# Attention layer of a graph network: the softmax denominators from a bf16 one-hot and edge weights in three bf16 parts

## The chip, the core and the metric

One core of one Trainium2 chip runs the whole kernel as one program. The metric is the device time of an execution in microseconds (us). A core has a TensorE (matrix products; in the profile PE, with its weight loads as PEld), a VectorE (DVE), a ScalarE (ACT), a GpSimd (POOL), a SyncE (SP) that issues transfers, and 16 DMA engines.

## The reference, cut to what matters

Two residual layers on a graph of 3125 nodes with 256 features and 53125 edges (50000 drawn, and one from each node to itself), sorted by target node. The first layer is two graph convolutions; the second, with which this document deals, is a pair of attention layers on the same input, of 4 heads of 64 and 8 heads of 32 columns. The kernel treats them as 16 heads of 32 columns.

```python
h = (x @ W).reshape(n_nodes, heads, out_ch)
alpha_s = jnp.einsum('nhc,hc->nh', h, a_src)
alpha_d = jnp.einsum('nhc,hc->nh', h, a_dst)
e = jax.nn.leaky_relu(alpha_s[src] + alpha_d[dst], negative_slope=0.2)
m = jax.ops.segment_max(e, dst, num_segments=n_nodes)
ex = jnp.exp(e - m[dst])
denom = jax.ops.segment_sum(ex, dst, num_segments=n_nodes)
a = ex / (denom[dst] + 1e-16)
msg = h[src] * a[:, :, None]
out = jax.ops.segment_sum(msg, dst, num_segments=n_nodes)
```

The results of both are joined, pass an ELU, are multiplied by a 512 x 256 matrix and added to the input. (The reference adds a self edge for each node once more; the kernel takes it from the node's own row.)

## The kernel before, in words

Three stages run one after the other: the ordering of the edges and the two graph convolutions take up to about 850 us, the attention layer the rest. All names and lines below are of the attention layer.

**Chunks.** The nodes are cut into 25 blocks of 125, the edges into chunks of 2304 (128 partitions x 18 tiles), each of which belongs to one block. A chunk's 18 tiles are two halves of 9 (`HALF`). There is one step for each chunk k, 25 here: the first five are written out, a loop of five steps follows, and the last five are written out again. `u` is the step's place among five.

**Data of a chunk.** GpSimd gathers the source nodes' rows (512 values and 16 scores) into `ring`, nine indirect transfers for each half (L1796); `ring` has five slots of a half, and a slot comes free when the denominators of its half are done (`f.used`, L1632). VectorE makes `hotb`, the one-hot of the edges' target nodes in bf16 (128 edges x 128 nodes for each tile, L1385), ScalarE casts it to `hot` in float32 (`hot_f32`, L1697). The weights of the edges, `ex` in float32 (128 x 18 x 16), are ScalarE's Exp (`edge_exp`, L1709) of `et`.

**A step on each engine, in program order.** Each engine has its own list, and waits on semaphores at the marked places; instructions of an engine run in order.

- VectorE (`gat_vector`): `weigh` multiplies the gathered rows by `ex`, first tiles 0 to 2, then 3 to 8 of the first half (L1494; it waits for `ex`); `result` of chunk k-2; `run_maxima` of chunk k+1 (waits for its rows; `ash` L1412, a scan L1415, `cpk` L1418); `read_den` of chunk k-1 copies the denominators from PSUM (L1500); `weigh` of the second half; `carry` of k+1 (L1423, L1424, writes `cin`); `node_sums` of k-1; `whole_runs` of k+1 (writes `fl`, L1434); `node_rows` of k-1; `edge_hot` and `edge_flags` of k+2; `node_maxima` of k+1 (waits for to_nodes, writes `rb`); `elu`; `edge_weights` of k+1 (waits for to_edges, writes `et`).
- TensorE (`gat_tensor`): sums of tiles 0 to 2 (`sums`, L1623: float32 one-hot by 512 weighed columns, into PSUM); `turn_last` of k+1 (L1590, waits for `cpk`); sums 3 to 7; `turn_back` of k+1 (L1596, waits for `cin`); sum 8; `denominators` of the first half (L1630: float32 one-hot by 16 columns of `ex`, nine products into 16 columns of PSUM); then, for the second half, sums with three groups of `to_nodes` of k+1 between them (L1604, float32 one-hot by 17 columns of `fl`), `out_turn` (L1637), sums, `to_edges` of k+1 (L1615, 54 bf16 products of 32 columns), a sum, `out_project` (L1644), a sum, `turn_hot` 0 of k+2 (L1583, six bf16 transposes of `hotb`), a sum, `turn_hot` 1, `denominators` of the second half, `turn_hot` 2.
- ScalarE (`gat_scalar`): `last_out` of k+1 (L1701, `cpT`), `out_parts` of k-1, `state_exp` and `edge_exp` of k+1, then three `hot_out` of k+2 (L1690, each copies six turned one-hots from PSUM), and `hot_f32` of k+2 (two casts, L1697).

`turn_hot` m waits until the copy before it has emptied its PSUM bank. So while VectorE weighs chunk k, ScalarE is at the end of its list of step k-1, with the copies and casts for chunk k+1.

```python
def hot_f32(act, it, u):
    for g in range(2):
        q = 2 * u + g
        act.wait_ge(s_hb, it * 2 * UNROLL + q + 1)
        act.copy(hot[:, q % SLOTS], hotb[:, q % SLOTS, :, 0:BP]).then_inc(f.hot, 1)
```

Of the kernel before, what the change touches and what calls it, by code (L numbers as in the profile page):

```python
# [15 lines left out]
BF16 = mybir.dt.bfloat16  # L16
I32 = mybir.dt.int32
ALU = mybir.AluOpType
ACT = mybir.ActivationFunctionType
AX = mybir.AxisListType  # L20
# [4 lines left out]
BP = 125  # L25
BLOCKS = N // BP
P = 128
TILES = 18
HALF = TILES // 2
CAP = P * TILES  # L30
UNROLL = 5
SLOTS = 5
# [6 lines left out]
HEADS = 2 * D // HW  # L39
# [55 lines left out]
def gnn(nc, x, src, dst, gw1, gb1, gw2, gb2, gamma, beta, aw1, as1, ad1, ab1, aw2, as2, ad2, ab2,  # L95
        wu, bu, out):
    ctx = ExitStack()
    with ctx:
# [3 lines left out]
        def sem(name):  # L102
            return ctx.enter_context(nc.semaphore(name))
# [31 lines left out]
        pb = [ctx.enter_context(nc.psum_tensor(f"bank{i}", [P, 512], F32)) for i in range(8)]  # L135
# [1149 lines left out]
        def sc(name, shape, dt=F32):  # L1285
            return phase_c.enter_context(nc.sbuf_tensor(name, shape, dt))
        with phase_c:
# [3 lines left out]
            hot = sc("hot", [P, SLOTS, HALF, BP])  # L1291
# [3 lines left out]
            hotb = sc("hotb", [P, SLOTS, HALF, P], BF16)  # L1295
# [26 lines left out]
            rb = sc("rb", [P, 3, 2 * HEADS], BF16)  # L1322
            et = sc("et", [P, TILES, HEADS])
            ex = sc("ex", [P, UNROLL, TILES, HEADS])
            ab5 = sc("ab5", [P, UNROLL, 2, HEADS])
            den = sc("den", [P, HEADS])
            dsum = sc("dsum", [P, HEADS])
# [11 lines left out]
            s_dc = sem("s_dc")  # L1339
            s_nf = sem("s_nf")  # L1340
            NUMB = [0, 1, 0, 1, 2]
# [15 lines left out]
            s_et = sem("s_et")  # L1357
            s_ex = sem("s_ex")
            s_ms = sem("s_ms")
            s_xr = sem("s_xr")  # L1360
            s_xt = sem("s_xt2")
            s_ng = sem("s_ng")
# [123 lines left out]
            def weigh(dve, k, u, g):  # L1486


                dve.wait_ge(s_ex, k + 1)
                rows = ring[:, (2 * u + g) % SLOTS].rearrange("p (j n) -> p j n", j=HALF)  # L1490
                for a, z in ((0, 3), (3, HALF)) if g == 0 else ((0, HALF),):
                    v = rows[:, a:z, 0:2 * D].rearrange("p j (h c) -> p j h c", h=HEADS)
                    w = ex[:, u, g * HALF + a:g * HALF + z].unsqueeze(3).to_broadcast([P, z - a, HEADS, HW])
                    dve.tensor_tensor(v, v, w, ALU.mult).then_inc(s_ms, 1)  # L1494

            def read_den(dve, k):

                b = slice(0, BP)
                dve.wait_ge(f.used, k * 2 + 2 + SLOTS)
                dve.tensor_copy(dsum[b], pb[3][b, 0:HEADS]).then_inc(s_dc, 1)  # L1500
                dve.wait_ge(s_dc, k + 2)

            def node_sums(dve, ch, k, u):
# [31 lines left out]
            def at(it, u, d):  # L1535

                return it + (u + d) // UNROLL, (u + d) % UNROLL

            def gat_vector(dve, ch, it, u, first=0, last=0):


                k = it * UNROLL + u
                weigh(dve, k, u, 0)
                if first < 1:
                    result(dve, k - 2, (u - 2) % UNROLL)
                if last < 2:
                    run_maxima(dve, ch, *at(it, u, 1))
                if first < 2:
                    read_den(dve, k - 1)
                weigh(dve, k, u, 1)  # L1550
                if last < 2:
                    carry(dve, ch, k + 1)
                if first < 2:
                    node_sums(dve, ch, k - 1, (u - 1) % UNROLL)
                if last < 2:
                    whole_runs(dve, ch, k + 1)
                if first < 2:
                    node_rows(dve, ch, k - 1, (u - 1) % UNROLL)
                if last == 0:
                    edge_hot(dve, ch, *at(it, u, 2))  # L1560
                    edge_flags(dve, ch)
                if last < 2:
                    node_maxima(dve, ch, k + 1, (u + 1) % UNROLL)
                if first < 2:
                    elu(dve, k - 1)
                if last < 2:
                    edge_weights(dve, ch, k + 1)
# [58 lines left out]
            def denominators(pe, k, u, g):  # L1626
                if g == 0:
                    pe.wait_ge(s_dc, k + 1)
                for j in range(HALF):
                    last = pe.matmul(pb[3][0:BP, 0:HEADS], hot[:, (2 * u + g) % SLOTS, j], ex[:, u, g * HALF + j],  # L1630
                                     start=(g == 0 and j == 0), stop=(g == 1 and j == HALF - 1))
                last.then_inc(f.used, 1)  # L1632

# [54 lines left out]
            def hot_out(act, k, m):  # L1688
                act.wait_ge(s_ot, 3 * k + m + 1)
                act.copy(hotT[:, 6 * m:6 * m + 6], pb4b[:, 0:6 * P].rearrange("p (j n) -> p j n", j=6)  # L1690
                         ).then_inc(s_oc, 1)
# [7 lines that stand above are left out]
            def last_out(act, k):  # L1699
                act.wait_ge(s_tp, k + 1)  # L1700
                act.copy(cpT[:].rearrange("p i n -> p (i n)"), pb[5][0:HEADS, 0:3 * P]).then_inc(s_tc, 1)  # L1701

            def state_exp(act, k, u):
                act.wait_ge(s_df, k + 1)
                act.activation(ab5[0:BP, u], dif[0:BP], ACT.Exp).then_inc(s_ab, 1)

            def edge_exp(act, k, u):
                act.wait_ge(s_et, k + 2)
                act.activation(ex[:, u], et[:], ACT.Exp).then_inc(s_ex, 1)  # L1709

            def out_parts(act, k):

                act.wait_ge(s_xt, k + 1)
                for c in range(4):
                    x_c = pb[7][:, c * BP:(c + 1) * BP]
                    last = act.activation(neg[:, c], x_c, ACT.Relu, bias=nabT[:, c:c + 1], scale=-1.0)  # L1716
                last.then_inc(s_ng, 1)
                for c in range(4):
                    act.activation(pos[:, c], pb[7][:, c * BP:(c + 1) * BP], ACT.Relu, bias=abT[:, c:c + 1])
                act.wait_ge(s_ng, k + 1)  # L1720
                act.activation(neg[:], neg[:], ACT.Exp, scale=-1.0).then_inc(s_el, 1)

            def gat_scalar(act, it, u, first=0, last=0):
                k = it * UNROLL + u
                nxt = at(it, u, 1)
                if last < 2:
                    last_out(act, k + 1)
                if first < 2:
                    out_parts(act, k - 1)
                if last < 2:  # L1730
                    state_exp(act, k + 1, nxt[1])
                    edge_exp(act, k + 1, nxt[1])
                if last == 0:
                    for m in range(3):
                        hot_out(act, k + 2, m)
                    hot_f32(act, *at(it, u, 2))
# [184 lines left out]
```

## Time and profile before

| what | value |
|---|---|
| median of 3 runs | 1738.25 us (1729.7 to 1742.03) |
| the profiled execution | 1733.38 us |
| its span, first to last instruction | 1731.6 us |
| mean granted TensorE clock of the span | 0.92 |
| attention layer, first to last Exp of the edge weights (24 steps) | 914.47 to 1687.75 us |

The profile is of one execution. Times in it are microseconds from the first instruction, durations of one instruction nanoseconds where a mean is given. A float32 product leaves two records. A bracket at the end of a row of the timeline is the engine's idle time ahead of it, with what released it. The granted clock is the share of TensorE's 2.4 GHz that it was given; its two levels are 1.00 (2.4 GHz) and 0.50 (1.2 GHz). A row of the windows has the stretch, its length, the busy time of PE, PEld, DVE, ACT and POOL with the number of instructions, the granted clock, the DMA engines' share and GB/s.

### The profile page before, as it was taken

How to read it: one execution, taken by the hardware profiler on the slowest of the kernel's cores; microseconds unless marked ns; L12 is line 12 of the kernel's file. 1: busy time of each engine (PE TensorE's matmuls, PEld its weight loads, DVE VectorE, ACT ScalarE, POOL GpSimd, SP SyncE). 2: the span in 40 equal slices, each digit the busy share in tenths (PEclk: the TensorE clock that was granted, in tenths of full speed). 3: DMA queues.
4: the chain of work that ended last, by engine and by line, in shares of the span. 5: the costliest groups of instructions: out<-in, count | busy, mean ns of one | idle time of the engine just before them, and what ended most of it. 6: DMA issues, size and time to landing. Idle time of an engine off the chain costs nothing.

```text
span 1731.6 us, 35656 instructions
## 1 busy us (share of the span) xinstructions
PE 1495.6 (86%) x12040; PEld 1096.2 (63%) x12040; DVE 1269.2 (73%) x2773; ACT 512.0 (30%) x1220; POOL 707.3 (41%) x777
## 2 busy tenths in 40 slices
PE   3907999999939999999328999999999999999996
PEld 2805888888838777777225666656556566566564
DVE  7658867776736777777317878878877888888874
ACT  1623443344324333333112123122212313223221
POOL 1025322332200000000076785775785677786820
PEclk9957999999969999999758999988998999999998
DMA  7000000000150111111184565664565566575631
GB/s 158 2 3 5 19 21 20 17 17 18 28 128 27 43 49 40 43 46 41 44 241 131 161 193 152 173 189 127 150 196 158 142 178 178 151 197 162 180 84 29
DMA packets 110269, 170.63 MB, mean 99 GB/s; under 512 B 54526, under 2 KB 73839, under 8 KB 110015
## 3 DMA queue, kind: packets, MB, share of 16 engines
q0 software_dynamic: 36000, 121.68, 24.9%
q1 hardware_dynamic: 74152, 47.44, 11.5%
q8 instruction: 67, 1.10, 0.3%
q14 instruction: 50, 0.41, 0.1%
HBM read 150.29 MB, written 19.21 MB: 98 GB/s over the span
## 4 chain that ended last, share of the span: by engine, by line
PE 23%; issue 9%; POOL 7%; DVE 7%; DMA 3%; ACT 1%; SPq 0%; DVEq 0%; POOLq 0%; ACTq 0%
PE bank L1623 12%; POOL ring L1796 7%; PE bank L1604 5%; PE bank L1630 3%; DMA ring<-table,idx 2%; DVE ring L1494 2%; PE bank L1615 1%; PE bank L1644 1%; DVE pre L1415 1%; PE bank L1637 1%; PE bank L1583 0%; DVE ash L1412 0%; DMA side_c<-side 0%; DVE car L1423 0%; DVE et L1474 0%
## 5 line engine op out<-in xcount | busy, mean ns | idle before, releaser
L1796 POOL DMA_INDIRECT ring<-table,idx x450 | 571.1, 1269 | 230.9 <-issue 140.9
L1623 PE MATMUL bank<-ring,hot 128*125 128x512 f32 x900 | 474.6, 650 | 4.7 <-issue 4.7
L1494 DVE TENSOR_TENSOR ring<-ring,ex 128x1536 f32<-128x1536 f32 (+2 forms) x75 | 249.6, 3356 | 19.5 <-ACT ex L1709 11.7
L823 PE MATMUL bank<-g_one,adj 125*128 125x257 bf16 x1875 | 246.3, 273 | 0.0
L1623 PEld LDWEIGHTS bank<-ring,hot 128*125 128x125 f32 x900 | 163.1, 201 | 122.0 <-issue 119.4
L823 PE MATMUL bank<-g_two,adj 125*128 125x257 bf16 x1875 | 237.2, 273 | 0.0
L808 ACT CAST adj<-bank 128x504 bf16<-128x504 f32 (+1 forms) x364 | 191.0, 535 | 76.1 <-PE bank L798 69.7
L823 PEld LDWEIGHTS bank<-g_two,adj 125*128 125x128 bf16 x1875 | 175.9, 98 | 21.2
L823 PEld LDWEIGHTS bank<-g_one,adj 125*128 125x128 bf16 x1875 | 172.1, 98 | 19.2
L798 PE MATMUL bank<-oh_d,oh_q 128*128 128x126 bf16 x1300 | 133.0, 220 | 26.4 <-DVE oh_d L186 25.6
L1812 POOL MEMSET endc<- 128x18 f32 x1 | 0.1, 114 | 381.0 <-POOLq L1259 381.0
L1716 ACT ACTIVATE neg<-bank,nabT 128x125 f32<-128x125 f32 x100 | 28.3, 366 | 410.9 <-PE bank L1637 410.9
L1604 PEld LDWEIGHTS bank<-fl,hot 128*125 128x125 f32 x900 | 121.3, 206 | 43.3 <-issue 43.3
L798 PEld LDWEIGHTS bank<-oh_d,oh_q 128*128 128x128 bf16 x1300 | 101.9, 100 | 39.4 <-DVE oh_d L186 27.7
L1604 PE MATMUL bank<-fl,hot 128*125 128x17 f32 x900 | 113.4, 267 | 1.9 <-DVE fl L1434 1.9
L186 DVE TENSOR_TENSOR oh_q<-iota_b,slots 128x3200 bf16<-128x3200 bf16 x52 | 94.7, 1821 | 27.3 <-PEq L1194 19.2
L1630 PEld LDWEIGHTS bank<-ex,hot 128*125 128x125 f32 x900 | 104.7, 189 | 13.0 <-issue 13.0
L880 POOL CAST src_v<-src_w 128x18 f32<-128x18 int32 x29 | 33.2, 1144 | 192.1 <-DMA cut<-steps_d 192.1
L1630 PE MATMUL bank<-ex,hot 128*125 128x16 f32 x900 | 103.5, 257 | 0.0
L186 DVE TENSOR_TENSOR oh_d<-iota_b,slots 128x3150 bf16<-128x3150 bf16 x52 | 94.5, 1818 | 0.0
L1690 ACT COPY hotT<-bank 128x768 bf16<-128x768 bf16 x75 | 59.9, 799 | 99.8 <-PE bank L1583 99.8
L1583 PEld LDWEIGHTS bank<-iden_b,hotb 128*128 128x128 bf16 x450 | 30.6, 104 | 61.0 <-issue 27.3
(287 smaller groups left out, 1980.3 us busy)
## 6 DMA issues: line engine op xcount, KB each, us to landing
self_h<-table SPq DMA_DIRECT2D x29, 257.8 KB
ring<-table,idx POOLq DMA_INDIRECT x450, 4.0
table<-row SPq DMA_DIRECT2D x25, 257.8 KB
parts_d<-stage SPq DMA_DIRECT2D x25, 188.0 KB
g_two<-parts_d SPq DMA_DIRECT2D x5, 842.2 KB
side_c<-side SPq DMA_DIRECT2D x29, 132.8 KB
xrow<-in_x_dram SPq DMA_DIRECT2D x27, 125.0 KB
side<-rowS SPq DMA_DIRECT2D x25, 132.8 KB
```

What stands on the lines that cost most here:

```text
L186: return dve.tensor_tensor(to.rearrange("p i (n t) -> p i n t", t=2), iota.unsqueeze(1).to_broadcast([p, count, width // 2, 2]), values.un ...
L798: last = pe.matmul(group_bank(k, g)[:, i * DW:(i + 1) * DW], oh_q[:, k.slot(1, 2), s], oh_d[:, k.slot(1, 2), s], start=True, stop=True)
L808: act.copy(adj[:, k.slot(1, 2), GROUPS[g][0]:GROUPS[g][0] + m, 0:DW], group_bank(k, g)[:, 0:m * DW].rearrange("p (i n) -> p i n", i=m)).th ...
L823: last = pe.matmul(bank[:, 0:w], adj[0:BP, k.slot(0, 2), s], G[g][:, s, lo:lo + w], start=(s == 0 and i == 0), stop=(s == NS - 1 and i == 2))
L880: ch.step(pool.tensor_copy(src_v[:], src_w[:, i]))
L1494: dve.tensor_tensor(v, v, w, ALU.mult).then_inc(s_ms, 1)
L1583: last = pe.transpose(pb4b[:, (j % 6) * P:(j % 6 + 1) * P], hotb[:, (2 * u + g) % SLOTS, j % HALF], iden_b[:])
L1604: last = pe.matmul(pb[5][0:BP, 400:401 + HEADS], hot[:, (2 * u + j // HALF) % SLOTS, j % HALF], fl[:, j], start=(j == 0), stop=(j == TILES ...
L1623: pe.matmul(pb[NUMB[u]][0:BP, :], hot[:, q, j], ring[:, q, j * ROW3:j * ROW3 + 2 * D], start=a, stop=z)
L1630: last = pe.matmul(pb[3][0:BP, 0:HEADS], hot[:, (2 * u + g) % SLOTS, j], ex[:, u, g * HALF + j], start=(g == 0 and j == 0), stop=(g == 1 a ...
L1690: act.copy(hotT[:, 6 * m:6 * m + 6], pb4b[:, 0:6 * P].rearrange("p (j n) -> p j n", j=6)).then_inc(s_oc, 1)
L1796: pool.indirect_dma_start(ring[:, q % SLOTS, j * ROW3:(j + 1) * ROW3], None, table3, bass.IndirectOffsetOnAxis(idx[:, u, t:t + 1], 0)).the ...
```

## The change

The denominators no longer multiply the float32 one-hot by the float32 weights. The weights are split into three bf16 parts, which lie side by side: the first part is the weight rounded to bf16, the second what that leaves, rounded again, the third what that leaves. `denominators` multiplies the bf16 one-hot `hotb` (all 128 columns) by 48 columns, and `read_den` adds the three results where it copied one. Seven pieces change:

- `edge_exp` (ScalarE): after the Exp, a copy of `ex` to the first part.
- `weigh` (VectorE): after tiles 0 to 2 of the first half a subtraction of 288 elements, which waits for that copy; after tiles 3 to 8 a second one, which waits for the second part and writes the third.
- `second_part` (ScalarE), new, at the head of `gat_scalar`: a copy of the remainder to the second part, which waits for the first subtraction.
- `denominators` (TensorE): bf16 operands, 48 columns, and a wait for the third part ahead of the first half.
- `read_den` (VectorE): a sum over the three parts.
- two buffers, `exb` (three places, taken by `NUMB[u]`, that is 0, 1, 0, 1, 2 for the five steps) and `exr`, and four semaphores.

```diff
@@ weigh
                     dve.tensor_tensor(v, v, w, ALU.mult).then_inc(s_ms, 1)
+                    if g == 0 and a == 0:
+                        dve.wait_ge(s_x0, k + 1)
+                        dve.tensor_tensor(exr[:], ex[:, u], exb[:, NUMB[u], :, 0], ALU.subtract).then_inc(s_x1, 1)
+                    elif g == 0:
+                        dve.wait_ge(s_x2, k + 1)
+                        dve.tensor_tensor(exb[:, NUMB[u], :, 2], exr[:], exb[:, NUMB[u], :, 1],
+                                          ALU.subtract).then_inc(s_x3, 1)
@@ read_den
-                dve.tensor_copy(dsum[b], pb[3][b, 0:HEADS]).then_inc(s_dc, 1)
+                dve.tensor_reduce(dsum[b], pb[3][b, 0:3 * HEADS].rearrange("p (i h) -> p h i", i=3),
+                                  AX.X, ALU.add).then_inc(s_dc, 1)
@@ denominators
                     pe.wait_ge(s_dc, k + 1)
+                    pe.wait_ge(s_x3, k + 1)
                 for j in range(HALF):
-                    last = pe.matmul(pb[3][0:BP, 0:HEADS], hot[:, (2 * u + g) % SLOTS, j], ex[:, u, g * HALF + j],
+                    last = pe.matmul(pb[3][:, 0:3 * HEADS], hotb[:, (2 * u + g) % SLOTS, j],
+                                     exb[:, NUMB[u], g * HALF + j].rearrange("p i h -> p (i h)"),
                                      start=(g == 0 and j == 0), stop=(g == 1 and j == HALF - 1))
@@ edge_exp
                 act.activation(ex[:, u], et[:], ACT.Exp).then_inc(s_ex, 1)
+                act.wait_ge(s_ex, k + 1)
+                act.copy(exb[:, NUMB[u], :, 0], ex[:, u]).then_inc(s_x0, 1)
+
+            def second_part(act, k, u):
+                act.wait_ge(s_x1, k + 1)
+                act.copy(exb[:, NUMB[u], :, 1], exr[:]).then_inc(s_x2, 1)
@@ gat_scalar
                 nxt = at(it, u, 1)
+                second_part(act, k, u)
                 if last < 2:
```

## Rows read from the trace of the kernel before

**Rows 1.** The page, busy time of the engines over the whole span.
```profile
PE 1495.6 (86%) x12040; PEld 1096.2 (63%) x12040; DVE 1269.2 (73%) x2773; ACT 512.0 (30%) x1220; POOL 707.3 (41%) x777
```
**Rows 2.** Windows: all 24 steps, and one step at full clock.
```profile
914.47:1687.75 773.28, 736.23 (x4669) 470.22 (x4670) 626.91 (x1437) 193.07 (x399) 533.47 (x411) 0.94 0.58 161
...
1372.41:1402.23 29.82, 28.98 (x198) 18.80 (x197) 26.80 (x61) 8.15 (x17) 22.15 (x18) 1.00 0.62 174
```
**Rows 3.** Chain of waits in the full-clock step: start, us, what.
```profile
1372.41 0.45 ACT ex L1709
...
1385.09 0.29 DVE cin L1424
...
1386.77 1.87 PE bank L1630 x18
...
1390.45 1.22 PE bank L1604 x12
```
**Rows 4.** Waits over the 24 steps: us in total, times, longest.
```profile
DVE ash L1412 <- DMA ring<-table,idx: 19.0, 6, 3.3
...
PE bank L1590 <- DVE cpk L1418: 15.6, 6, 2.7
...
DVE ring L1494 <- issue: 7.0, 2, 3.6
```
**Rows 5.** Groups by line and form, attention layer: count, busy us, mean ns, idle before.
```profile
L1630 PE MATMUL bank<-ex,hot 128*125 128x16 f32 x900 | 103.5, 257 | 0.0
...
L1615 PE MATMUL bank<-rb,hotT 125*128 125x32 bf16 x1350 | 37.9, 177 | 5.4 <-DVE rb L1463 4.9
L1615 PEld LDWEIGHTS bank<-rb,hotT 125*128 125x128 bf16 x1350 | 36.2, 96 | 24.3 <-issue 18.8 <-DVE rb L1463 5.6
...
L1434 DVE TENSOR_TENSOR fl<-pre,lastf 128x288 f32<-128x288 f32 x25 | 16.3, 652 | 0.0
...
L1432 DVE TENSOR_TENSOR pre<-pre,tmp 128x288 f32<-128x288 f32 x25 | 11.4, 458 | 0.9
...
L1709 ACT ACTIVATE ex<-et 128x288 f32<-128x288 f32 x25 | 11.1, 443 | 76.9 <-DVE et L1484 76.9
...
L1484 DVE TENSOR_SCALAR et<-et 128x288 f32<-128x288 f32 x25 | 8.3, 331 | 0.9
...
L1500 DVE COPY dsum<-bank 125x16 f32<-125x16 f32 x25 | 4.3, 172 | 3.2 <-PE bank L1630 3.2
```
**Rows 6.** Timeline of VectorE in the full-clock step.
```profile
1372.88 5.03 DVE L1494 TENSOR_TENSOR ring<-ring,ex 128x1536 f32<-128x1536 f32 x2 [0.51 <-ACT ex L1709]
...
1379.46 0.17 DVE L1418 COPY cpk<-pre 128x16 f32<-128x16 f32 x1
...
1388.99 0.66 DVE L1434 TENSOR_TENSOR fl<-pre,lastf 128x288 f32<-128x288 f32 x1
```
**Rows 7.** Timeline of ScalarE in the same step, after its Exp at 1372.41.
```profile
1375.55 0.80 ACT L1690 COPY hotT<-bank 128x768 bf16<-128x768 bf16 x1 [0.60 <-PE bank L1583]
1377.82 0.80 ACT L1690 COPY hotT<-bank 128x768 bf16<-128x768 bf16 x1 [1.47 <-PE bank L1583]
1378.52 2.16 ACT L1697 CAST hot<-hotb 128x1125 f32<-128x1125 bf16 x2
```
**Rows 8.** Chain of waits through a gather, after the Exp at 1436.39.
```profile
1439.51 1.94 PE bank L1630 x18
...
1469.56 5.75 DMA ring<-table,idx
```
**Rows 9.** Windows: the six steps with a gather wait, the dearest and the sum.
```profile
1132.72:1170.40 37.68, 34.01 (x198) 21.64 (x197) 26.36 (x61) 8.15 (x18) 27.53 (x21) 0.86 0.63 174
...
sum 210.20, PE 191.25 PEld 121.44 DVE 158.84 ACT 48.90 POOL 164.49; mean PE 31.87 PEld 20.24 DVE 26.47 ACT 8.15 POOL 27.41
```
**Rows 10.** Windows around to_nodes of another step.
```profile
1189.97:1193.39 3.42, 3.42 (x28) 2.94 (x26) 3.07 (x16) 0.00 (x0) 2.58 (x3) 1.00 0.78 252
1193.39:1200.21 6.82, 6.82 (x23) 4.74 (x23) 2.08 (x10) 1.51 (x7) 5.22 (x6) 0.50 0.79 216
```

More of the change, by code:

```diff
@@ L1324, in gnn @@
             ex = sc("ex", [P, UNROLL, TILES, HEADS])
+            exb = sc("exb", [P, 3, TILES, 3, HEADS], BF16)
+            exr = sc("exr", [P, TILES, HEADS])
             ab5 = sc("ab5", [P, UNROLL, 2, HEADS])
@@ L1359, in gnn @@
             s_ms = sem("s_ms")
+            s_x0 = sem("s_x0")
+            s_x1 = sem("s_x1")
+            s_x2 = sem("s_x2")
+            s_x3 = sem("s_x3")
             s_xr = sem("s_xr")
```

## The prediction

> **What bounds the kernel now.** I read the page first: TensorE is busy 86% of the span [rows 1], but that is a mean over three stages, and the change touches only the attention layer, which runs from about 850 us to the end. So I cut that stage at its Exp instructions on ScalarE, one for each chunk of edges, and read the pieces as windows. The first Exp starts at 914.47, the last at 1687.75: 24 steps in 773.28 us, 32.2 us each. They are not alike. A step at the full granted clock, such as the one from 1372.41, takes 29.82 us [rows 2].
>
> In that step the chain of waits is a loop through three engines: the Exp of the edge weights; VectorE with two pieces of the weighing, the next chunk's maxima, the third piece and the carry, which ends with `cin`; TensorE with the turned carry, one sum, nine denominators, two sums and to_nodes; VectorE again, to_edges, VectorE, and the next Exp [rows 3]. The first nine denominators (18 records, 1.87 us) are on this loop. The second nine stand on TensorE between to_edges and the next `cin`, beside VectorE's part of the loop.
>
> What lengthens the other steps, from the waits: VectorE waits six times for gathered rows, 19.0 us; twice it has 3.5 us ahead of the weighing, which no wait explains, where an ordinary step has 0.51 [rows 6], so about 6 us in all [rows 4]. After 24 x 29.82 = 715.7, 19.0 and 6.0, 32.6 of the 773.28 us are left: the price of the low clock, 1.36 a step.
>
> **What the change takes from TensorE.** Nine float32 products are 18 records now, 1.87 us in the chain. The trace has no bf16 product of 48 columns. The nearest is to_edges, bf16 weights of 128 columns and 32 moving ones: 1350 records in 37.9 us of busy time, 28 ns each, which gives 9 x 28 = 0.25 us; from the other side, a whole weight load of 96 ns laid bare for each product gives 0.87 [rows 5]. I take 0.30, being nearer to to_edges: 1.57 us less for each block. Most of it has no effect, because of what is late next:
> - First block. In the full-clock step to_nodes begins at 1390.45 [rows 3]. Its operand `fl` is ready on VectorE at 1388.99 + 0.66 = 1389.65 [rows 6], 4.28 after `cin`, whatever TensorE does. So the loop gains 1390.45 - 1389.70 = 0.75 us, and TensorE waits out the other 0.8. With 0.87 for a block the gain is the same 0.75.
> - Second block. Its end lets TensorE turn the last six one-hots, which ScalarE copies out before it makes the float32 one-hots. But that turn also waits for ScalarE's second copy, which ends at 1375.55 + 0.80 = 1376.35 [rows 7]. So the third copy, at 1377.82 now, moves to about 1376.93: 0.89 earlier, not 1.57.
>
> **What it adds**, in time after the Exp's start:
> - The first bf16 copy on ScalarE: 288 elements, as many as the Exp, which takes 443 ns [rows 5]. It ends at about +0.92; VectorE asks for it after the first piece, at about +2.2. So it is hidden behind that piece; bare it would cost 0.44.
> - The remainder on VectorE, between the two pieces. Nearest row: the float32 tensor_tensor of 288 elements, 458 ns; below it a tensor_scalar at 331, above it one that writes with a stride, 652 [rows 5]. I take 0.46. The second piece is queued behind it; the pair ended at +5.50 [rows 6] and now ends at +5.96.
> - The second bf16 copy on ScalarE stands at the head of ScalarE's next step, in order behind the third copy and the two casts to float32. These start at 1378.52, +6.11, and take 2.16 [rows 7]; 0.89 earlier they end at +7.38. With 0.44 for the copy (estimates: 0.30 in proportion to the 768 elements in 0.80, and 0.80 itself) VectorE may go on at +7.85. It has stood there since +5.96: a stall of 1.89 us. Behind the waiting instruction are queued the result, the copies of the gathered rows, the scan, `cpk` (TensorE waits for it), the third piece and `cin`: the loop itself.
> - The third part on VectorE, 0.46, done at +8.31. It went on from +5.50 before, so all that is queued comes 2.81 later.
> - The sum over the three parts in place of the copy from PSUM: 48 elements where 16 took 172 ns [rows 5]. I take 0.05 more; bounds 0 and 0.28.
> - TensorE's new wait is over 8 us ahead of its use: nothing.
>
> A step at full clock: 29.82 + 2.81 + 0.05 - 0.75 = 31.93 us.
>
> **What goes with it.** From the end of the second denominators (1439.51 + 1.94 = 1441.45) to the landing of the last gathered row (1469.56 + 5.75 = 1475.31) 33.9 us pass [rows 8]. The slot came free 5.06 after an Exp and the rows were wanted 6.0 after the next, 30.8 us later, hence the waits of about 3.1. With the slot free at +3.4, the rows wanted at +8.8 and 31.93 between, there are 37.3 us: the 19.0 us of waiting go. At full clock the 24 steps then take 24 x 31.93 + 6.0 = 772.3, against 773.28. Before the clock is counted, the change is a draw.
>
> **The clock.** TensorE works some 3 us less in a step that is 2 us longer, and its idle time stands in few places: ahead of the turned `cpk`, ahead of the turned carry (about 0.9) and ahead of to_nodes (0.8). The first is the long one. In the six steps with a gather wait TensorE waited 15.6 us for `cpk` [rows 4], 2.6 each where `cpk` was 3.17 late, so it has 0.57 to spare; now `cpk` is 2.81 late and TensorE 0.89 early, which makes a gap of 3.1 in every step. These six steps thus show what such a gap, in the same place, does: they take 210.20 us, the dearest 37.68 with a granted clock of 0.86 [rows 9]. Without their 19.0 us and 6 x 29.82 = 178.9, 12.3 us are left, 2.05 a step for the low clock, against 1.36 over all steps. I take 2.05 for each of the 24, 49 us; bounds 0 and, as in the dearest, 37.68 - 3.2 - 29.82 = 4.7.
>
> 772.3 + 49 = 821.5, 48 us over 773.3. The tail turns no one-hots for a later chunk and so has no stall; I count it at nothing. The profiled execution took 1733.4 for its span of 1731.6; 48 more makes 1781.6. The median of the runs shown is 4.9 above that execution: forecast 1786 us.
>
> A rule of the Trainium skill gives another price for the clock, page "TensorE: Matmul & The Clock Gate", section "Why this matters for your kernels": the clock is lost by idle gaps between bursts of matmuls. By that rule only the gap at `cpk` counts, as in rival B, and the time is B's. The trace disagrees in one place: with TensorE busy for 3.42 of 3.42 us, in the thin to_nodes products, the clock went to 0.50 for the next 6.82 us [rows 10].
>
> **Rivals.**
> A. *ScalarE is early and the saving shows.* If the second copy were through when VectorE comes at +5.96, the stall is nought: 29.82 + 0.46 + 0.46 + 0.05 - 0.75 = 30.04 a step, 727 with those two holds. The gather then has 30.04 + 7.0 - 3.4 = 33.6 for its 33.9, about even. With half of the low clock's price of before, 16, that is 743: 30 faster, 1708. It decides at the start of the casts, which would have to be at +3.3, where the row shows +6.1. For it speaks only that ScalarE is busy for 193 of 773 us [rows 2]; against it, that ScalarE works in order and the copy stands last.
> B. *The clock is lost at the gap alone.* The sums after the gap recover it, and to_nodes, no longer behind thin denominators, keeps it. Five sums at half clock lose at most 1.7 us, of which the wait for the carry takes in 0.9: 0.8 in perhaps half of the steps, 10 us. 772.3 + 10 = 782, 9 over, 1747. For it: a step of 29.82 has the same to_nodes at full clock. Against it: there it has no gaps beside it.
> C. *Every step is as the dearest.* 24 x 4.7 = 113: 885, 112 over, 1850. Against it: the six show 2.05 in the mean [rows 9].
> D. *The products gain nothing*, at two weight loads of 96 ns each: 1.73 a block. The loop gains 0.14 for 0.75, and the stall is 0.7 longer: 24 x 1.3 = 31 more than forecast, 1817.
>
> **How the numbers follow.** A measurement of this kernel tells about 1% from no change, 17 us. Chances: forecast, with its own range 1757 to 1820, 0.55; A 0.10; B, with a part of to_nodes' price 1733 to 1757, 0.20; C 0.06; D 0.05; none of these 0.04, half below A's time and half above C's. The open durations (two subtractions, the copy, the sum) move 24 steps by -10 to +30. The range 1733 to 1822 leaves out A, C and the rest, 0.20. Slower by over 1%: 0.55 + 0.05 + 0.06 + 0.02, and the uppermost of B, 0.02, 0.70 in all. Within 1%: 0.18. Faster: 0.12.
>
> **What would show it.** Right: VectorE waits about 1.9 us for the second part in each step, 45 us in the waits; the wait for gathered rows is near nought; 25 x 18 denominators take about 0.3 us per nine; TensorE waits some 3 us for `cpk` and under 1 for `fl`; the granted clock between first and last Exp falls from 0.94 to about 0.90. Wrong in the first step: no such wait on VectorE. Wrong in the last: steps of 32 us at full clock, a clock of 0.94 or more, and a time near 1740.

## The result, and the profile after

The changed kernel takes 1776.18 us (median of 4 runs, 1762.94 to 1783.17), the kernel before on the same chip 1737.43 (median of 4 as well): 1.022 times as long, 95% interval 1.015 to 1.029. The forecast was 1786, slower.

The profiled execution after takes 1774.42 us, 41.0 more than that of before. The 24 steps between the first and the last Exp account for more than all of it: 818.36 us for 773.28 [rows 2], 45.1 more. What lies ahead of them is 1.3 shorter and what follows them 2.8 (1772.6 - 1731.52 = 41.1 us, before 43.9).

On the page, TensorE is now busy for less of a longer span (the row that answers to [rows 1]):

```profile
PE 1468.7 (83%) x11590; PEld 1034.8 (58%) x11590; DVE 1288.9 (73%) x2823; ACT 530.4 (30%) x1270; POOL 724.0 (41%) x777
```

The windows of the 24 steps, and of a cheap and a dear one among them (columns as in [rows 2]):

```profile
913.16:1731.52 818.36, 713.40 (x4246) 414.18 (x4247) 645.24 (x1485) 211.00 (x448) 550.79 (x412) 0.88 0.55 152
...
1215.50:1247.60 32.10, 27.91 (x180) 15.91 (x179) 27.33 (x63) 8.90 (x19) 23.37 (x18) 0.95 0.59 164
1281.25:1317.19 35.94, 31.88 (x180) 18.57 (x179) 27.14 (x63) 8.90 (x20) 26.48 (x20) 0.81 0.66 179
```

In these steps too TensorE does less (713 us busy for 736), and yet the granted clock is lower, 0.88 for 0.94. There are two kinds of step: twelve take 34.9 to 37.7 us, the other twelve 30.0 to 33.7. The cheap one shown has a clock of 0.95, the dear one of 0.81.

The waits over the 24 steps, where [rows 4] answers (engine, tile, line, what it waited for; us in total, times, longest; `to_nodes` is L1618 now, `turn_last` L1604):

```profile
PE bank L1604 <- DVE cpk L1424: 61.6, 22, 3.1
...
DVE exb L1506 <- ACT exb L1731: 41.0, 22, 2.0
...
PE bank L1618 <- DVE fl L1440: 11.2, 21, 1.0
DVE ring L1500 <- issue: 6.8, 2, 4.0
```

The wait for gathered rows is gone (19.0 us before). In its place VectorE waits for the second bf16 part in 22 steps, 1.9 each (called the stall below). TensorE waits some 3 us for `cpk` in nearly every step, and, which it did in none of the 24 steps before, for `fl` ahead of to_nodes.

The cheap step from 1215.50 on ScalarE, where [rows 7] answers: the Exp, the first bf16 copy, the third `hotT` copy, the casts and, last, the second bf16 copy:

```profile
1215.50 0.44 ACT L1725 ACTIVATE ex<-et 128x288 f32<-128x288 f32 x1 [2.69 <-DVE et L1490]
1215.97 0.43 ACT L1727 CAST exb<-ex 128x288 bf16<-128x288 f32 x1
...
1220.05 0.80 ACT L1706 COPY hotT<-bank 128x768 bf16<-128x768 bf16 x1 [0.60 <-PE bank L1597]
1220.75 2.16 ACT L1713 CAST hot<-hotb 128x1125 f32<-128x1125 bf16 x2
1222.81 0.43 ACT L1731 CAST exb<-exr 128x288 bf16<-128x288 f32 x1
```

And on VectorE, where [rows 6] answers: the first subtraction, the third part with the stall in its bracket, the sum over the parts:

```profile
1217.65 0.45 DVE L1503 TENSOR_TENSOR exr<-ex,exb 128x288 f32<-128x288 f32 x1
...
1223.28 0.46 DVE L1506 TENSOR_TENSOR exb<-exr,exb 128x288 bf16<-128x288 f32 x1 [1.91 <-ACT exb L1731]
...
1225.38 0.21 DVE L1513 TENSOR_REDUCE dsum<-bank 125x16 f32<-125x48 f32 x1
```

TensorE's nine products of the denominators in that step, with the sums behind them:

```profile
1233.04 0.39 PE L1645 MATMUL bank<-exb,hotb 128*128 128x48 bf16 x9
1233.27 1.96 PE L1637 MATMUL bank<-ring,hot 128*125 128x512 f32 x4
```

The row's 0.39 us reach from the first start to the last modelled end; the sums start 0.23 us after the products did. In [rows 3] nine took 1.87.

Where a dear step loses its time is seen on TensorE, in the timeline of the step from 1281.25 around to_nodes:

```profile
1298.93 1.96 PE L1637 MATMUL bank<-ring,hot 128*125 128x512 f32 x4
1301.34 1.46 PE L1618 MATMUL bank<-fl,hot 128*125 128x17 f32 x12 [0.45 <-DVE fl L1440]
1302.64 1.10 PE L1637 MATMUL bank<-ring,hot 128*125 128x512 f32 x2
1303.58 1.46 PE L1618 MATMUL bank<-fl,hot 128*125 128x17 f32 x12
1304.88 2.05 PE L1637 MATMUL bank<-ring,hot 128*125 128x512 f32 x2
1306.72 2.54 PE L1618 MATMUL bank<-fl,hot 128*125 128x17 f32 x12
```

The same sum takes 1.10 us and then 2.05, the same six products of to_nodes (12 records) 1.46 and then 2.54: the clock fell between the second group and the third. That step cut into stretches: the wait for `cpk`, the sums after it, to_nodes, and what follows:

```profile
1288.34:1291.29 2.95, 0.01 (x2) 0.04 (x2) 2.25 (x7) 0.60 (x2) 2.34 (x3) 0.97 0.68 186
1291.29:1300.89 9.60, 9.60 (x29) 4.00 (x29) 9.24 (x13) 0.47 (x1) 8.38 (x5) 0.83 0.55 112
1300.89:1304.88 3.99, 3.54 (x27) 3.09 (x27) 3.76 (x11) 0.00 (x0) 3.08 (x4) 0.98 0.88 259
1304.88:1313.38 8.50, 8.50 (x23) 5.20 (x24) 4.32 (x25) 2.77 (x10) 6.37 (x8) 0.50 0.83 247
```

The clock falls twice: after the wait for `cpk` (0.83 over the sums), and in to_nodes (0.50 for 8.50 us). The cheap step has the first fall too, with 0.82 over its sums, but not the second. So two places compete for the price of the clock, and the experiments are about which of them pays.

### The profile page after: what moved, and what is told of

Its sections match the earlier page's. It is cut to its first block, busy times and chain, and to the rows that moved or that the text cites. A ratio compares the mean times of both kernels' runs of the same rounds, so it can differ in the third digit from the quotient of the medians.

```text
span 1772.6 us, 34881 instructions
## 1 busy us (share of the span) xinstructions
PE 1468.7 (83%) x11590; PEld 1034.8 (58%) x11590; DVE 1288.9 (73%) x2823; ACT 530.4 (30%) x1270; POOL 724.0 (41%) x777
## 4 chain that ended last, share of the span: by engine, by line
PE 24%; DVE 12%; issue 9%; ACT 5%; POOL 1%; DMA 1%; SPq 0%; DVEq 0%; ACTq 0%; POOLq 0%
PE bank L1637 10%; PE bank L1618 7%; ACT hot L1713 3%; PE bank L1660 2%; PE bank L1629 2%; DVE ring L1500 2%; PE bank L1597 2%; ACT hotT L1706 1%; DVE pre L1421 1%; DVE acc L1527 1%; POOL ring L1819 1%; DVE acc L1525 1%; DVE fl L1440 1%; PE bank L1653 1%; DVE pre L1438 1%
## 5 line engine op out<-in xcount | busy, mean ns | idle before, releaser
L1819 POOL DMA_INDIRECT ring<-table,idx x450 | 588.7, 1308 | 254.2 <-issue 136.7
L1637 PE MATMUL bank<-ring,hot 128*125 128x512 f32 x900 | 504.7, 686 | 8.0 <-issue 7.1
L1637 PEld LDWEIGHTS bank<-ring,hot 128*125 128x125 f32 x900 | 173.9, 214 | 140.2 <-issue 135.1
L1618 PEld LDWEIGHTS bank<-fl,hot 128*125 128x125 f32 x900 | 131.9, 225 | 61.8 <-issue 61.8
L1618 PE MATMUL bank<-fl,hot 128*125 128x17 f32 x900 | 127.3, 284 | 13.1 <-DVE fl L1440 13.1
L1604 PE MATMUL bank<-ident,cpk 128*16 128x128 f32 x75 | 15.9, 333 | 86.2 <-DVE cpk L1424 86.2
L1597 PE MATMUL bank<-iden_b,hotb 128*128 128x128 bf16 x450 | 39.6, 227 | 44.0 <-ACT hotT L1706 20.0
```

Source lines behind the costliest of these rows:

```text
L1597: last = pe.transpose(pb4b[:, (j % 6) * P:(j % 6 + 1) * P], hotb[:, (2 * u + g) % SLOTS, j % HALF], iden_b[:])
L1618: last = pe.matmul(pb[5][0:BP, 400:401 + HEADS], hot[:, (2 * u + j // HALF) % SLOTS, j % HALF], fl[:, j], start=(j == 0), stop=(j == TILES ...
L1637: pe.matmul(pb[NUMB[u]][0:BP, :], hot[:, q, j], ring[:, q, j * ROW3:j * ROW3 + 2 * D], start=a, stop=z)
L1819: pool.indirect_dma_start(ring[:, q % SLOTS, j * ROW3:(j + 1) * ROW3], None, table3, bass.IndirectOffsetOnAxis(idx[:, u, t:t + 1], 0)).the ...
```

## The experiments

All are edits of the changed kernel unless said otherwise. The clock is told by one number for each of the two places. I cut every step at the start of TensorE's wait for `cpk`, at the end of the last work ahead of to_nodes, and at the next Exp, and summed the length x 2 x (1 - granted clock) of each of the 24 pieces: the us that the engine ran at 1.2 GHz *between cpk and to_nodes*, and *from to_nodes on*. The gap is TensorE's mean idle time ahead of to_nodes. The us of the second column are medians; the ratio is to the kernel before, run beside it on the same chip, with its 95% interval; the columns from the 24 steps on are of the one profiled execution. The kernels ran on several chips, on which the kernel before took 1731.92 to 1737.43 us, so I compare kernels of different chips by their ratios. On one chip each are e1, e2, e3 and f1; f2, b1, p1 and a1; b2, b3, b4 and r1.

| kernel | us (runs) | ratio | 24 steps, us | gap, us | half clock, cpk to to_nodes | half clock, from to_nodes |
|---|---|---|---|---|---|---|
| before | 1737.43 (4) | | 773.28 | 0.00 | 36 | 42 |
| after | 1776.18 (4) | 1.022 (1.015 to 1.029) | 818.36 | 0.47 | 66 | 115 |
| e1_second_early | 1784.63 (4) | 1.030 (1.026 to 1.033) | 828.38 | 0.86 | 0 | 229 |
| e2_second_before_casts | 1781.37 (4) | 1.027 (1.021 to 1.032) | 825.57 | 0.86 | 1 | 228 |
| e3_one_cast_ahead | 1750.40 (10) | 1.007 (1.004 to 1.011) | 792.34 | 0.56 | 40 | 99 |
| f1_fill_cpk | 1791.35 (4) | 1.034 (1.030 to 1.038) | 834.69 | 0.86 | 0 | 147 |
| f2_fill_nodes | 1753.05 (10) | 1.011 (1.007 to 1.015) | 788.35 | 0.12 | 54 | 48 |
| b1_early_fill_nodes | 1725.97 (10) | 0.994 (0.990 to 0.998) | 767.89 | 0.13 | 34 | 21 |
| p1_products_alone | 1755.36 (10) | 1.011 (1.007 to 1.015) | 800.59 | 0.82 | 7 | 183 |
| a1_parts_alone | 1805.41 (4) | 1.038 (1.029 to 1.047) | 851.00 | 0.00 | 68 | 71 |
| b2_two_groups | 1712.87 (4) | 0.987 (0.984 to 0.991) | 758.29 | 0.06 | 46 | 0 |
| b3_three_groups | 1718.46 (10) | 0.993 (0.990 to 0.997) | 764.77 | 0.06 | 45 | 14 |
| b4_two_groups_no_shift | 1738.98 (10) | 1.002 (0.998 to 1.006) | 786.76 | 0.73 | 21 | 107 |
| r1_before_two_groups | 1725.43 (10) | 0.993 (0.990 to 0.997) | 779.03 | 0.00 | 30 | 32 |

### Take the stall away: e1, e2, e3

ScalarE makes the second part earlier: between the first and the second `hotT` copy (e1), after the third and ahead of the casts (e2), or between the two casts (e3). The call at the head of the step goes.

```diff
@@ gat_scalar, e1
-                second_part(act, k, u)
...
-                    for m in range(3):
-                        hot_out(act, k + 2, m)
+                    hot_out(act, k + 2, 0)
+                if last < 2:
+                    second_part(act, k + 1, nxt[1])
+                if last == 0:
+                    hot_out(act, k + 2, 1)
+                    hot_out(act, k + 2, 2)
@@ gat_scalar, e3
+                    hot_f32(act, *at(it, u, 2), gs=(0,))
+                if last < 2:
+                    second_part(act, k + 1, nxt[1])
+                if last == 0:
+                    hot_f32(act, *at(it, u, 2), gs=(1,))
```

> The second bf16 copy on ScalarE is moved ahead: between the first and the second copy of turned one-hots, where ScalarE was idle for 0.6 us and the remainder is ready. My theory: the changed kernel's loss is VectorE's wait for that copy (1.9 us a step, 41.0 us in the waits) with what it pulls down of the clock. Then the wait goes to nought, a step at full clock takes about 32.1 - 1.9 = 30.2, the gathered rows come about in time, and the kernel takes 1700 to 1725 us, faster than the one before the change. Rival: VectorE's 0.9 us of added work and the idle TensorE are what costs, and the wait is in slack; then it stays above 1750.

> The second bf16 copy stands behind all three copies of one-hots, but ahead of the two casts to float32. By my theory only the casts (2.16 us) make it late: it would end at about +5.75 after the Exp, VectorE asks at +5.96, so the time is within 6 us of the version with the copy moved further ahead, and the casts, 0.4 later, cost nothing. Rival: the third copy of one-hots, which waits for TensorE, is late as well where the clock is low; then half of the gain is missing and waits of 1 us and more remain in many steps.

> The second bf16 copy stands between the two casts: half of what makes it late. If the loss goes with the length of the wait, the wait is 0.85 instead of 1.9 us a step, a step takes about 31.0 at full clock, and the kernel about 1738 us, half way between the changed kernel and the version without the wait. If the loss is a matter of the clock alone, which falls or does not, the time is near one of the two ends.

I expected the time to fall with the stall, to 1700 to 1725 us; in e1 and e2 it didn't. VectorE no longer waits for the second part there at all, and both kernels are at least as slow as the changed one. e1's step from 1496.73, its part up to to_nodes, the second and third group of to_nodes, and the whole, as windows:

```profile
1496.73:1514.90 18.17, 14.54 (x69) 6.57 (x68) 17.27 (x24) 6.23 (x9) 12.41 (x6) 1.00 0.37 91
...
1517.35:1523.95 6.60, 6.60 (x27) 5.56 (x26) 2.82 (x16) 0.00 (x0) 5.08 (x5) 0.50 0.74 232
...
1496.73:1531.38 34.65, 31.01 (x180) 18.88 (x179) 27.04 (x63) 9.01 (x20) 24.45 (x18) 0.85 0.55 156
```

Up to to_nodes the step is at full clock; the wait for `cpk` has shrunk with the stall (18.6 us in 20 steps, 61.6 in the changed kernel). Then the clock falls in to_nodes, and it does so in 21 of e1's 24 steps, which take 32.7 to 36.0 us. In these 21 steps TensorE waits for `fl`, 1.0 us each:

```profile
PE bank L1618 <- DVE fl L1440: 20.7, 21, 1.0
```

What the stall gave back, to_nodes took. e3 is the exception: with half of the stall left (18.1 us in 21 steps) it takes 1750, 1.5% less than the changed kernel, and neither half way (1738) nor at one of the ends. In eight of its steps the wait for `fl` is only 0.3 us, to_nodes keeps its clock, and the step takes 31.2 to 31.3; of nine steps in which that wait is 1.0, eight lose the clock and take 33.8 to 37.0. My theory that the stall on VectorE alone makes the kernel slower had fallen; what was left was the clock, and the question at which gap.

### Fill one gap or the other: f1, f2, b1

Useless bf16 products of 224 columns, into a free part of a PSUM bank, keep TensorE busy: 22 of them ahead of `turn_last` (f1), 6 ahead of to_nodes (f2), 8 there together with e1's edit (b1). They are work added to the kernel.

```diff
+            def fill(pe, u, n):
+                rows = hotb[:, (2 * u + 1) % SLOTS].rearrange("p j n -> p (j n)")
+                for _ in range(n):
+                    pe.matmul(pb[6][:, 288:512], iden_b[:], rows[:, 0:224], start=True, stop=True)
@@ gat_tensor, f1: if last < 2, ahead of turn_last
+                fill(pe, u, 22)
@@ gat_tensor, f2: after the sum ahead of the first group of to_nodes (b1: 8)
+                    if i == 0:
+                        fill(pe, u, 6)
```

> The changed kernel with its wait, and with 22 bf16 products of 224 columns, of no use, on TensorE in the 2.9 us gap ahead of the turned cpk. Theory of the prediction: that gap brings the clock down and the low clock costs some 45 us over the 24 steps; then the granted clock goes to 0.93 or more and the time to 1735 to 1750. Rival: after the gap TensorE has time to spare before the carry, the falls there cost little, and the price is paid at to_nodes, where TensorE is on the loop; then the clock rises to about 0.91 and the time stays at 1760 to 1775. If the products run into the wait for cpk they cost up to 0.5 us a step.

> The changed kernel, with six bf16 products of 224 columns, of no use, on TensorE where it waits for fl ahead of the first to_nodes group (0.5 us a step there). New theory, after the copy was moved ahead and the time rose: what costs is the clock at to_nodes, where TensorE is on the loop and where the shorter denominators have left an idle gap. Then dense work in that gap keeps the clock: most steps near 32.1 us, granted clock 0.93 or more, 1735 to 1750 us. Rival: the gap there has nothing to do with it; then the six products cost up to 0.3 a step where the clock is low, and the time is 1770 to 1785.

> The second copy moved ahead (no wait on VectorE) and eight such products in the gap ahead of to_nodes, which is 1.0 us there. New theory: both prices are paid off, the loop's 30.2 us and the clock; 24 steps take about 735 us, the kernel 1690 to 1710. Rival: without the wait on VectorE something else sets the step at 34.7 (gather, or TensorE's work), as all steps were alike at 34.2 to 36; then the time stays above 1760 and the granted clock rises alone.

f1 has no fall left between `cpk` and to_nodes, and is slower than either theory had it (1735 to 1750, or 1760 to 1775). One of its cheap steps, the first group of to_nodes in it, and the part of a dear step from to_nodes on:

```profile
1118.21:1150.32 32.11, 28.37 (x202) 17.45 (x201) 27.34 (x63) 8.90 (x20) 22.91 (x17) 1.00 0.55 149
...
1138.35 1.45 PE L1618 MATMUL bank<-fl,hot 128*125 128x17 f32 x12 [0.98 <-DVE fl L1440]
...
1238.65:1254.71 16.06, 16.06 (x111) 11.63 (x112) 9.78 (x40) 2.78 (x11) 10.34 (x10) 0.68 0.75 223
```

32.11 us at 1.00, where the changed kernel takes 32.10 at 0.95: in such a step the fall after the wait for `cpk` costs nothing. The sums run slower, but end where TensorE would wait for `fl` anyway: it does so for 0.40 us in the changed kernel's step at 1235.63, for 0.98 in both of f1's steps. f1 is even slower as a whole: it comes to that wait early in 21 steps, and is longer at half clock from to_nodes on (147 us for 115). The wait does not bring the fall every time: in 8 of these 21 steps, as in the cheap one shown, the clock stays up. What decides between them stays open.

f2 fills the other gap, and about half of the loss comes back: 1.1% over the kernel before for 2.2%, with intervals that only touch (1753 us, where 1735 to 1750 was expected). Its stall is still there, yet the half clock from to_nodes on drops from 115 to 48 us (in its fastest execution, which is the profiled one):

```profile
DVE exb L1506 <- ACT exb L1738: 40.1, 22, 2.1
...
PE bank L1618 <- DVE fl L1440: 2.9, 8, 0.4
```

b1, without the stall and with the gap filled, takes 1725.97, by the ratios 2.7% less than the changed kernel, with 8 useless products a step more. (I expected 1690 to 1710; VectorE waits 21.1 us for gathered rows in b1, in 8 steps.) Now the stall shows: with the gap open its removal brings nothing (e1, e2), with the gap filled 27 us of the median on the same chip (f2 to b1). The two causes are not a sum: each covers the other.

### One part of the change alone: p1, a1

p1 keeps the bf16 products and the first copy; the second and third part are set to nought once, so the two subtractions and the second copy are left out of the computation, and the denominators are those of the weights rounded to bf16. a1 makes all the parts and takes the denominators from float32 operands as before; the parts are unused.

```diff
@@ p1, weigh: both subtractions and their waits go; denominators, gat_scalar
-                    pe.wait_ge(s_x3, k + 1)
+                    pe.wait_ge(s_x0, k + 1)
...
-                second_part(act, k, u)
@@ a1, denominators (read_den copies 16 columns again)
+                    last = pe.matmul(pb[3][0:BP, 0:HEADS], hot[:, (2 * u + g) % SLOTS, j], ex[:, u, g * HALF + j],
```

> The bf16 products and the first bf16 copy alone; the second and third part of the weights are left out (set to nought once), and with them both subtractions, the second copy and VectorE's waits. The denominators are those of the weights rounded to bf16. By the prediction's sum a step takes 29.1 us and the rows come 1 to 2 us late now and then: 1700 to 1715. By the new theory the products bring the gap ahead of to_nodes, and the clock falls there in most steps, as with the copy moved ahead: 33 to 35 us a step, 1750 to 1785, so that the products alone make the kernel slower.

> The split alone: both copies, both subtractions and the waits stay, the denominators are the float32 products of before (the parts are made and not used). The second copy comes 0.9 later than in the changed kernel, the wait is 2.8 us a step, and nothing is saved on TensorE's side of the loop: 29.8 + 3.7 = 33.5 a step at full clock. By the sum 1800 to 1830. By the new theory there is no gap ahead of to_nodes, and the clock falls there as often as before the change or less: 33.5 to 34 a step, 1790 to 1805.

p1 says most: apart from the first copy and the sum over 48 columns it only has less work than the kernel before, and it is 1.1% slower. Its step at full clock takes 28.97 us for 29.82, as much faster as the products promise. But TensorE now comes to to_nodes ahead of `fl`, in 20 steps by 1.0 us:

```profile
PE bank L1611 <- DVE fl L1440: 19.8, 20, 1.0
```

and most of its steps take 34.0 at a clock of 0.85. a1, with the float32 denominators, has no such gap; it pays for the split alone, with a stall of 2.5 us in the mean:

```profile
DVE exb L1506 <- ACT exb L1729: 60.0, 24, 2.8
```

24 steps in 851.00. The bf16 products then take 32.6 us off (818.36): they do gain where the split's stall already costs more. Why a1 has 71 us at half clock from to_nodes on, without a gap there, no run told; the kernel before has 42 there, without a gap as well, and in [rows 10] its clock falls behind 3.42 us in which TensorE does to_nodes and a sum without a pause. So the gap is not the only thing behind which it falls.

### Real work into the gap: b2, b3, b4, r1

If the gap ahead of to_nodes is the cause, a real sum moved into it should do what f2's useless products did. b3 is e2 with one sum moved ahead of to_nodes. b4 is e2 with to_nodes in two groups of nine instead of three of six. b2 has both. r1 is the kernel before with b4's grouping.

```diff
@@ gat_tensor, b2
-                sums(pe, u, 1, range(0, 1))
-                for i in range(3):
-                    sums(pe, u, 1, range(i + 1, i + 2))
-                    if last < 2:
-                        to_nodes(pe, *nxt, range(i * (TILES // 3), (i + 1) * (TILES // 3)))
+                sums(pe, u, 1, range(0, 3))
+                if last < 2:
+                    to_nodes(pe, *nxt, range(0, HALF))
+                sums(pe, u, 1, range(3, 3 + 2))
+                if last < 2:
+                    to_nodes(pe, *nxt, range(HALF, TILES))
@@ gat_tensor, b3: sums 0 and 1 first, and in the loop
-                    sums(pe, u, 1, range(i + 1, i + 2))
+                    sums(pe, u, 1, range(i + 2, i + 3))
```

> Edit to the changed kernel: the second part is cast on ScalarE after the third hotT copy and ahead of the hot casts (as in e2_second_before_casts), the third sum of the second block is issued ahead of to_nodes, into the wait for fl, and to_nodes goes in two groups of nine products with two sums between them, not in three groups of six with one. Nothing is left out. Theory (the clock is lost at to_nodes, in the wait for fl and the thin products around it): most of the 24 steps come out near 30.2 us, as in b1_early_fill_nodes, at a clock of 0.96 or more, without the useless products of that kernel; the 24 steps sum to 725 to 765 us and the whole to 1685 to 1725 us. Rival (the second denominators and the stall of VectorE set the time, the clock only follows): as e2_second_before_casts, 1775 to 1790 us. Second rival (thin products lose the clock however they are grouped): steps near 34, 1750 to 1790 us.

> As b2_two_groups, but to_nodes stays in its three groups of six products with one sum between them; only the sum moved into the wait for fl and the earlier second part remain. If the wait for fl is what loses the clock, it comes out within 1% of b2_two_groups, 1690 to 1730 us. If the grouping of the thin products decides, it stays near e2_second_before_casts, 1750 to 1785 us.

> As e2_second_before_casts, with to_nodes in two groups of nine and two sums between them, but no sum moved: two sums stand ahead of the first group, as in the changed kernel, so that the wait of TensorE for fl (1.0 us in about 20 steps of it) stays. If the wait for fl loses the clock: near e2_second_before_casts, 1760 to 1785 us. If the grouping alone recovers it: 1690 to 1735 us. Between the two if each has a share.

> The kernel before, float32 denominators and all, with the one edit that to_nodes goes in two groups of nine products with two sums between them. Theory that the low clock that the kernel before has on its loop also comes from to_nodes: its 24 steps fall from 773 to 750 or less and the whole to 1700 to 1725 us, at a clock above 0.94. Rival (the low clock of the kernel before is that of the steps that wait for a gather): 1725 to 1740 us, no difference that can be told.

b3 against e2 is the place of one sum, no work added or left out: 1781 becomes 1718, and 228 us at half clock become 14. b3's 24 steps and one of them:

```profile
911.65:1676.42 764.77, 657.55 (x4248) 381.20 (x4249) 645.87 (x1485) 209.84 (x447) 583.43 (x412) 0.95 0.58 163
1265.58:1295.74 30.16, 26.19 (x180) 15.30 (x179) 27.29 (x63) 8.84 (x20) 23.43 (x16) 1.00 0.60 163
```

b4 against e2, the grouping with the gap left open, brings 42 us and keeps 107 at half clock. Each has a share, and b2 has no half clock from to_nodes on at all. Its windows: the 24 steps, one step, and to_nodes in that step (compare the thin stretch of [rows 10]):

```profile
914.09:1672.38 758.29, 650.09 (x4248) 376.25 (x4249) 646.62 (x1485) 209.74 (x447) 586.61 (x411) 0.96 0.59 164
1422.07:1452.21 30.14, 26.25 (x180) 15.35 (x179) 27.28 (x63) 8.89 (x19) 25.11 (x17) 1.00 0.61 167
1440.25:1445.89 5.64, 5.64 (x40) 4.67 (x41) 5.08 (x22) 0.00 (x0) 4.25 (x4) 1.00 0.89 267
```

b2, at 1712.87, is 1.3% faster than the kernel before and, by the ratios, 3.4% faster than the changed one, with the change's arithmetic whole. What is late next is the gather again, as in the kernel before [rows 4]:

```profile
POOL ring L1821 <- PE bank L1645: 23.2, 11, 5.3
DVE ash L1418 <- DMA ring<-table,idx: 22.5, 9, 2.6
```

GpSimd waits only 23 us for a free slot, where the changed kernel's waited 115.7. The 11 steps in which VectorE waits for rows, or has the unexplained wait ahead of the weighing, take 32.7 to 34.1 us, the other 13 29.8 to 30.6.

r1 is 0.7% faster than before, inside the 1% that such a measurement tells, and at 1725.43 between the two times expected. In the profiled execution, one of its slowest at 1738.10, the half clock from to_nodes on is 0.5 us in 22 steps together and 31 in the other two. Whether the low clock of the kernel before comes from to_nodes stays open.

## Why the prediction came out near, and where it was wrong

- **The loop.** The terms checked came out near their sizes. Nine products: the next sum starts 0.23 us after they do (0.30 predicted). The loop's gain from them: 0.85 in p1 (0.75). Third `hotT` copy at 1220.05 - 1215.50 = +4.55 (+4.52). VectorE goes on at +7.78 (+7.85), a stall of 1.91 (1.89). The subtraction 0.45, the copy 0.43, the sum over the parts 0.21. A step at full clock: 32.11 in f1 (31.93).
- **What goes with it.** The gather waits went, as said; the wait for `cpk` is 2.86 us ahead of 1225.50 (3.1), that for `fl` under 1.
- **The price of the clock, its size.** 818.36 - 24 x 32.1 - 6.8 = 41 us, where 49 was predicted. The loop came 5 us dearer (777.2 for 772.3), so that the 24 steps are 3.1 us under the predicted 821.5. Another 4.1 come from ahead of the steps and from the tail, which I counted at nothing: 1774.4 for an execution put at 1781.6.
- **The price of the clock, its place: here the prediction failed.** It said that the six steps with a gather wait "thus show what such a gap, in the same place, does", and charged 2.05 us a step to the wait for `cpk`. f1 filled that gap and won nothing. The price is paid in to_nodes, some 3 to 5 us in one half of the steps and next to none in the other, because TensorE comes there before `fl`: what fills that gap takes the half clock behind it from 115 to 48 us (f2), or from 228 to 14 (b3 against e2). The prediction had that gap in its list, at 0.8 us, and passed it over for the longer one. That the sizes nearly agree, 41 us for 49, is luck, and no support for the reason given.
- **The rule of the Trainium skill.** In the changed kernel the clock does fall after the wait of 2.9 us, to 0.82 over the sums of the cheap step (66 us at half clock in the 24 steps). The Trainium skill, page "TensorE: Matmul & The Clock Gate", section "Why this matters for your kernels", says that idle gaps between bursts lose the clock, and the trace agrees; f1 shows that this fall was free. The same section of the Trainium skill advises, for matmuls with few output rows, to run all tiles of the contraction before the next transfer is waited for, or to pad, as the clock otherwise swings with every tile. Here dense sums and no transfers stand between the thin products (17 moving columns), so the runs show only a neighbouring case: from to_nodes on, 228 us at half clock in e2, with three groups; 107 in b4, with two; 0 in b2, with two and the gap filled as well.
- **Rival B** was half right. The fall at `cpk` costs little, as it said (10 us over the 24 steps; f1 shows none of it); that to_nodes "keeps" the clock was wrong. f2, where to_nodes mostly does, takes 1753 for B's 1747.
- **Rival A** had the step right without the stall: 30.14 in b2 for its 30.04. But the stall's end was not enough: e1 and e2 meet A's condition and take 1785 and 1781, not 1708. A needed the gap at to_nodes closed as well; b2 has both and takes 1713.
- **C and D** were far off: the mean price was 1.7 us a step, and the products gained.

So the kernel is slower for two reasons that cover each other: the second part comes 1.9 us late on the loop, and faster products bring TensorE to to_nodes before its operand, where the clock is lost. Against b3, which has neither, the ratios put the stall alone at 1.8% of the kernel before, some 31 us (f2, with its useless products), the gap alone at 3.3%, some 58 (e2), and both together at 2.9%, some 50 (the changed kernel).

## What to carry to other kernels

Less work on TensorE can cost time: look where it will stand idle afterwards, and above all whether thin products on the loop come next. The gap that cost time here was not the longest, but the one whose slow stretch ends on the loop; the one behind which a wait stands anyway was free. Before the order of the engines is changed elsewhere, move a dense product into that gap, and take away causes in pairs, since one that is covered by another shows nothing alone.

## What was not expected of the hardware

- A gap of 1.0 us ahead of to_nodes, with the thin float32 products behind it, went with a clock of 1.2 GHz in 21 of 24 steps (e1), though the same wait left it at full speed in 8 steps of f1; one sum of about 1 us moved into the gap ended nearly all of the half clock (e2 to b3).
- Eight useless products a step made a kernel 3.5% faster, by the ratios (e1 to b1).
- Nine bf16 products with 128 columns of weights and 48 moving columns hold up the next sum by 0.23 us only, some 26 ns each, where nine float32 products of 16 columns took 1.87.
